# Another order of the work ahead of an attention loop: first maxima between left-over chunks, value tiles behind them

## The edit

PRE_ORDER writes out the order ahead of the loop: L is a left chunk, s a scan unit, v a value tile, t the turn of the left maxima. The ring ahead of the loop has four banks in place of two (left) and three (scans). ScalarE drains a value tile behind the copies of the scan unit that follows it in the order, and issues the loads of the query rows two scans later. The wait for the scan banks moves behind the ring products. The two transfers of the left rows are issued by SP, between its key loads for pair 1 and pair 2, in place of ScalarE. The products that keep TensorE warm around the turn write bank 0 in place of 4.

```diff
-TURN_LAG = 3
+PRE_ORDER = "LLvsLsLsstvsvsv"
...
-    jobs = [("left", 0, kc) for kc in range(NC)]
-    for n in range(NSCAN):
-        jobs.append(("scan", 0, n))
-        if n == TURN_LAG:
+    jobs, ahead = [], []
+    lefts, units = iter(range(NC)), iter([(0, 1), (2, 3), (4,), (5, 6), (7, 8), (9,)])
+    for token in PRE_ORDER:
+        ahead.append((token, len(jobs)))
+        if token == "L":
+            jobs.append(("left", 0, next(lefts)))
+        elif token == "s":
+            jobs += [("scan", 0, n) for n in next(units)]
+        elif token == "t":
             jobs.append(("turn_left", 0, 0))
...
-    return (5, 7, 6)[(j - FIRST_SCAN) % 3] if j >= FIRST_SCAN else (5, 7)[j % 2]
+    return (5, 7, 6, 4)[j % 4] if j < PRE else (5, 7, 6)[(j - PRE) % 3]
...  SP:
                 for part in range(3):
                     load_k(p, slice(0, S), part, k_loaded[p])
+                if p == 1:
+                    sp.wait_ge(ring_drained, drains(job_index("turn_left", 0)))
+                    for g in range(2):
+                        sp.dma_start(qop[64 * g:64 * g + SHIFT, :, LEFT:NQ],
+                                     left_rows[:, :].rearrange("a (b g n) -> a b g n", g=2, n=NLEFT)[:, :, g, :])\
+                          .then_inc(left_loaded, 16)
...  ScalarE:
-            drain_v(0)
...
-            for n in range(NSCAN):
+            QLOAD_AT = 2
+
+            def copy_scan(n):
                 act.wait_ge(scan_filled, n + 1)
+                if n == 0:
+                    act.wait_ge(lo_done, NC + 1)
                 if n >= SCAN_RING:
-                    act.wait_ge(ring_drained, drains(scans[n - SCAN_RING]))
+                    act.wait_ge(ring_drained, drains(job_index("scan", 0, n - SCAN_RING)))
                 act.activation(scan_in[:, n % SCAN_RING, :], scan_bank(n), ACT.Relu).then_inc(scan_copied, 1)
-                if n in beside_scan:
-                    drain_v(pre[beside_scan[n]][1])
...
+            made = taken = 0
+            for token, j in AHEAD:
+                if token == "v":
+                    made += 1
+                elif token == "s":
+                    first = JOBS[j][2]
+                    for n in range(first, first + (2 if SCANS[first][1] < 4 else 1)):
+                        copy_scan(n)
+                    while taken < made:
+                        drain_v(taken)
+                        taken += 1
+            while taken < made:
+                drain_v(taken)
+                taken += 1
...  TensorE:
                     for n in both:
                         ring_free(j + n - at)
-                        if n >= SCAN_BANKS:
-
-                            pe.wait_ge(scan_copied, n - SCAN_BANKS + 1)
+                        if same_bank_before(j + n - at) is None:
+
+                            pe.wait_ge(dve_drained, nth["k", BANK_OF_K.index(ring_bank(j + n - at))][1])
                     for n in both:
                         max_scores(ring(j + n - at), p, 2 * half, t + n - at).then_inc(ring_filled, 1)
+                    for n in both:
+                        if n >= SCAN_BANKS:
+
+                            pe.wait_ge(scan_copied, n - SCAN_BANKS + 1)
...
+            filled_v = 0
+            for token, j in AHEAD:
+                if token == "v":
+                    fill_pre(FIRST_V + filled_v)
+                    filled_v += 1
+                else:
+                    fill_ring(j)
+                    if token == "s" and JOBS[j][2] % 5 < 4:
+                        fill_ring(j + 1)
```

More of the change, by code:

```diff
@@ L158, in lay_out_loop @@
     assert not groups and seen["S"] == KPS * NSTEP and seen["A"] == NSTEP and seen["o"] == NP0
[L159 to L164, removed]
+    return jobs, ahead, pre, loop
+JOBS, AHEAD, PRE, LOOP_ORDER = lay_out_loop()
 SCALAR_KINDS = ("u",)
 def ring_bank(j):
-    return (5, 7, 6)[(j - FIRST_SCAN) % 3] if j >= FIRST_SCAN else (5, 7)[j % 2]
+    return (5, 7, 6, 4)[j % 4] if j < PRE else (5, 7, 6)[(j - PRE) % 3]
 def drained_by(j):
@@ L448, in build @@
                ("k", 3, 4, "dve"), ("v", 0, 3, "act")]
[L449 to L452, removed]
+        FIRST_V = len(pre) - 1
+        pre += [("v", c, 3, "act") for c in range(1, NC)]
         nth, seen = {}, {"act": 0, "dve": 0}
@@ L457, in build @@
         drained = {"act": act_drained, "dve": dve_drained}
+        BANK_OF_K = [pre[nth["k", c][0]][2] for c in range(NC)]
         def bank(kind, c):
@@ L482, in rows_of @@
             return slice(n, n + STRIDE * (PAIR - 1) + 1, STRIDE)
-        LEFT_AT = 6
         BUSY = [24, 0, 59]
@@ L776, in layer0_scalar @@
             act.wait_ge(vst_ones, 1)
-            drain_v(0)
-            scans = [j for j, job in enumerate(JOBS) if job[0] == "scan"]
-            for n in range(NSCAN):
+            QLOAD_AT = 2
+            def copy_scan(n):
                 act.wait_ge(scan_filled, n + 1)
+                if n == 0:
+                    act.wait_ge(lo_done, NC + 1)
                 if n >= SCAN_RING:
-                    act.wait_ge(ring_drained, drains(scans[n - SCAN_RING]))
+                    act.wait_ge(ring_drained, drains(job_index("scan", 0, n - SCAN_RING)))
                 act.activation(scan_in[:, n % SCAN_RING, :], scan_bank(n), ACT.Relu).then_inc(scan_copied, 1)
-                if n in beside_scan:
-                    drain_v(pre[beside_scan[n]][1])
-                if n == 0:
+                r = n - QLOAD_AT
+                if r == 0:
                     act.wait_ge(q_stored, 3 * 16)
[L791 to L798, removed]
+                if 0 <= r < NPROD:
+                    act.dma_start(qop[rows_of(SHIFT + r), 1:NP0, :], q_heads[Q_PART[r], :, 1:NP0, :]).then_inc(q_loaded, 16)
+            made = taken = 0
[12 more added lines that the diff above has]
+                taken += 1
             act.activation(warm_col[:, :], prm[:, 0:1], ACT.Exp).then_inc(exp_warm, 1)
@@ L913, in keep_warm @@
                 for _ in range(n):
-                    pe.matmul(ps[:, 4, :], ident_bf[:, :], partsK[:, 2, 0:CH], start=True, stop=True)
+                    pe.matmul(ps[:, 0, :], ident_bf[:, :], partsK[:, 2, 0:CH], start=True, stop=True)
             def fill_ring(j):
@@ L923, in fill_ring @@
                     if at < 2:
-                        pe.wait_ge(dve_drained, nth["k", 2 * at][1])
+                        pe.wait_ge(dve_drained, nth["k", BANK_OF_K.index(ring_bank(j))][1])
                     if at == 0:
@@ L948, in fill_ring @@
                         ring_free(j + n - at)
+                        if same_bank_before(j + n - at) is None:
+                            pe.wait_ge(dve_drained, nth["k", BANK_OF_K.index(ring_bank(j + n - at))][1])
+                    for n in both:
+                        max_scores(ring(j + n - at), p, 2 * half, t + n - at).then_inc(ring_filled, 1)
+                    for n in both:
                         if n >= SCAN_BANKS:
                             pe.wait_ge(scan_copied, n - SCAN_BANKS + 1)
-                    for n in both:
-                        max_scores(ring(j + n - at), p, 2 * half, t + n - at).then_inc(ring_filled, 1)
                     for n in both:
@@ L1045, in layer0_tensor @@
             keep_busy(pe, BUSY[0], 7)
-            lefts = [j for j in range(PRE) if JOBS[j][0] == "left"]
-            beside_left = range(FIRST_BESIDE - 1, FIRST_BESIDE)
-            for n in range(beside_left.start):
+            for n in range(FIRST_V):
                 if pre[n][0] == "q":
```

## The computation

```python
xn = _layernorm(x, axis=-1)
qkv = (xn @ W_qkv + b_qkv).reshape(B, S, 3, H, hd)
q, k, v = (qkv[:, :, 0], qkv[:, :, 1], qkv[:, :, 2])
attn = jnp.einsum('bqhd,bkhd->bhqk', q, k) / jnp.sqrt(jnp.asarray(hd, xn.dtype))
attn = jax.nn.softmax(attn, axis=-1)
attn_out = jnp.einsum('bhqk,bkhd->bqhd', attn, v).reshape(B, S, D)
```

## The kernel as it stood

| | before |
|---|---|
| time, median of 3 | 236.95 us (236.47 to 237.13) |
| profiled execution | 237.95 us, span of the slowest core 235.7 us |
| TensorE matmul (PE) busy | 212.3 us, 90% |
| VectorE (DVE) busy | 170.7 us, 72% |
| ScalarE (ACT) busy | 149.6 us, 63% |
| TensorE in 30.80 to 46.60 us | 11.35 busy of 15.80, granted clock 1.00 |
| TensorE in 66.00 to 100.00 us | 33.35 busy of 34.00 |

### One profiled run, no edit

One profiled execution on the slowest core, in us unless ns is written; L12 is line 12 of the kernel. 1 busy time (PEld: TensorE's weight loads), 2 busy tenths in 40 slices (PEclk: granted clock), 3 DMA queues, 4 the chain that ended last, 5 costly groups with the idle time before them and its releaser, 6 DMA issues.

```text
span 235.7 us, 5039 instructions; the slowest of 8 cores (233.1 to 235.7 us)
## 1 busy us (share of the span) xinstructions
PE 212.3 (90%) x1809; PEld 108.9 (46%) x1809; DVE 170.7 (72%) x450; ACT 149.6 (63%) x291; POOL 104.4 (44%) x174
## 2 busy tenths in 40 slices
PE   6289966899899999999999989999979989999993
PEld 6254523322323324325332322355729746768893
DVE  3796744489999789998999899755148355756772
ACT  4337444677596876785988688855552378665630
POOL 5035888899999945990000038003000022243320
PEclk9857999999999999999999999999999999999999
DMA  5960366665200059963000240000000000000000
GB/s 135 176 87 20 86 123 137 106 106 91 34 3 0 4 129 240 300 191 131 3 0 3 67 202 4 0 4 0 3 0 3 0 0 0 3 0 1 4 0 22
DMA packets 11926, 14.26 MB, mean 60 GB/s; under 512 B 2573, under 2 KB 10302, under 8 KB 11390
## 3 DMA queue, kind: packets, MB, share of 16 engines
q1 hardware_dynamic: 10546, 13.05, 24.1%
q10 hardware_dynamic: 1356, 0.90, 1.5%
HBM read 8.21 MB, written 0.40 MB: 36 GB/s over the span
## 4 chain that ended last, share of the span: by engine, by line
PE 71%; DVE 15%; ACT 6%; DMA 3%; issue 3%; SPq 0%; DVEq 0%; ACTq 0%
PE ps L1040 13%; DVE tile_max L1171 11%; PE ps L1028 8%; PE ps L896 7%; PE ps L1516 4%; DMA x_sb<-x_in 3%; PE ps L494 3%; PE ps L1499 3%; PE ps L892 3%; PE ps L976 3%; PE ps L1486 3%; PE ps L986 3%; PE ps L1006 3%; PE ps L930 2%; PE ps L870 2%
## 5 line engine op out<-in xcount | busy, mean ns | idle before, releaser
L814 ACT ACTIVATE probs<-ps 128x656 f32<-128x656 f32 x128 | 85.5, 717 | 29.2 <-PE ps L1028 28.4
L1171 DVE TENSOR_REDUCE tile_max<-ps 128x1 f32<-128x512 f32 x140 | 88.4, 684 | 6.8 <-PE ps L896 5.3
L1040 PE MATMUL ps<-probs,arena 128*9 128x328 f32 x512 | 47.5, 442 | 0.4 <-ACT probs L814 0.2
L1028 PE MATMUL ps<-qop,arena 64*128 64x328 bf16 x256 | 35.4, 305 | 1.4 <-ACT probs L814 1.1
L1428 POOL TENSOR_TENSOR rot_x<-rot_x,rinv 128x408 f32<-128x408 f32 x16 | 13.5, 868 | 49.3 <-DVE rinv L1642 49.3
L896 PE MATMUL ps<-arena,qop 64*128 64x512 bf16 x128 | 24.4, 379 | 5.1 <-DVE scan_max L1272 2.2
L1028 PEld LDWEIGHTS ps<-qop,arena 64*128 64x128 bf16 x256 | 11.7, 93 | 30.4 <-ACT probs L814 16.9
L690 POOL TENSOR_TENSOR partsK<-partsK,xqT 128x1024 f32<-128x1024 f32 x3 | 7.0, 2365 | 33.2 <-DMA partsK<-gate_rows 33.2
L1568 ACT ACTIVATE rot_x<-rot_x,nmax 128x204 f32<-128x204 f32 x32 | 14.5, 455 | 5.1 <-DVE nmax L1634 5.1
L896 PEld LDWEIGHTS ps<-arena,qop 64*128 64x128 bf16 x128 | 7.2, 93 | 21.8 <-DVE tile_max L1171 15.6
L1634 DVE CUSTOM_DVE_ANT_0 rot_x<-ps,masks 128x204 f32<-128x204 f32 x32 | 9.9, 367 | 7.3 <-PE ps L1486 7.3
(11 more groups left out here) (214 smaller groups left out, 373.6 us busy)
## 6 DMA issues: line engine op xcount, KB each, us to landing
arena<-partsK SPq DMA_DIRECT2D x42, 64.0 KB, 2.4
wqkv_sb<-wqkv_in SPq DMA_DIRECT2D x1, 1536.0 KB, 10.5
partsK<-gate_rows SPq DMA_DIRECT2D x1, 1536.0 KB, 7.5
w_in<-rot_x SPq DMA_DIRECT2D x2, 528.0 KB, 5.5
x_sb<-keep_in SPq DMA_DIRECT2D x1, 1056.0 KB, 10.3
x_sb<-x_in SPq DMA_DIRECT2D x4, 256.0 KB, 8.1
arena<-ones SPq DMA_DIRECT2D x2, 512.0 KB, 12.0
we_sb<-we_in SPq DMA_DIRECT2D x1, 512.0 KB
```

Of the source, the lines that this page charges most:

```text
L814: act.activation(probs[:, e % NPROBS, :, :], exp_ps[e % 2], ACT.Exp, scale=SC0).then_inc(probs_ready, 1)
L1028: mm = pe.matmul(exp_ps[e % 2][:, g, :], kop[rows, p, P * kt:P * (kt + 1)], qop[rows, p, :], start=True, stop=True)
L1040: mm = pe.matmul(av_ps[32 * j:32 * j + SUM, :], vst[:, KPS * kk + i, 2 * p + g, :], probs[:, (2 * s + i) % NPROBS, g, :], start=(kk == 0), ...
L1171: dve.tensor_reduce(to, ring(j), AX.X, ALU.max).then_inc(ring_drained, 1)
```

## A guess before measuring

The last ScalarE drain ahead of the loop was taken to bound the start: ending near 43.2 us, warm-up 43.3, turn 44.4, so 0.2 to 0.3 us gained with the loop unchanged. Forecast 236.6 us, range 235.5 to 237.5.

## Timing with the edit

The kernel now needs 0.86% more time.

The kernel after takes 239.36 us (median of 13 executions, 236.06 to 240.41), against 236.47 us for the kernel before, measured beside it. The medians are 1.2% apart; the ratio is 1.0086, with an interval of 1.0059 to 1.0114, so the kernel is slower by 0.9% or a little more. This ratio, and every later ratio and count of core spans but the first, leaves out executions in which a whole die ran long or that lie more than 1.5% above the fastest of their kernel: here four of 13, the profiled one (239.68 us) among them.

What follows compares the result with a forecast made beforehand.

Steps and rivals of the forecast that it cites:

- value tiles would be held by the order of ScalarE's drains: Ahead of the loop: tiles share one bank, each drained only behind the next scan copies, leaving 0.2 to 0.3 of 2.7 us.
- the sum: Ahead of the loop: first scan near 27.6, warm-up near 43.3, turn near 44.4 us; gain 0.2 to 0.3 us.
- idle time of TensorE costs only its own length: Ahead of the loop: waits entered as time only, products at row durations (value tile 1.1 us); no clock cost.
- the slowest core moves like the typical one: Whole kernel: unstated assumption; one walk of the order gave 236.6 us, with no separate term for differing cores.
- left rows in SP's queue cost nothing: SP's queue: later loads pushed back 2 to 4 us, but needed no earlier than 48 us, so no cost.
- The strongest way to the slower side: Recurrence's weights or left rows land late behind SP's wait, holding the loop 1 us: 238.0 us; chance of slower 0.17.

## Review

### Why the prediction was wrong

I had forecast 236.6 us, practically no change, with a chance of 0.17 for slower. The measured time is 239.36 us, a ratio of 1.0086. The main cause is TensorE's clock: TensorE now stands idle for 1.74 us ahead of value tile 2 and for 1.18 us ahead of tile 3. On some cores the granted clock then falls from 1.00 to 0.50 for about 10 us, which leaves them with a mean clock under 0.97; in 11 of 13 executions one to three of the eight cores had such a mean, and they end at 236.1 to 238.6 us instead of 233.6. With the first of these gaps filled by products whose results are discarded, and every wait kept, the kernel took 236.78 us (ratio 0.9995); with both filled, 236.46 us (0.9976). Neither had one of 64 core spans with a mean clock under 0.97. The unaltered change, run again beside the second of these, had five of 32 and took 238.31 us, though its ratio of 1.0043 (0.9985 to 1.0101) is no verdict by itself.

- **That value tiles would be held by the order of ScalarE's drains, and most of the gain lost there: right.** I expected the second tile drained about 3.7 us after its product began, and the loop some 0.2 to 0.3 us earlier for a first scan that starts over 3 us earlier. On core 7, which kept its clock, the first scan came 3.4 us sooner and the first scores 0.9 us sooner, counted from the first left chunk. From the first scan to the warm-up the sum had 15.7 us (27.6 to 43.3), and this core took 15.5 (25.37 to 40.86). With each tile drained as soon as it is made, which takes most of the wait away, the kernel took 234.05 us (0.9884). One row was misread, without consequence: the left-over chunks come every 1.64 us in the rows (three from 25.88 to 30.81 us), and about 1.35 us is their busy time alone.
- **That idle time of TensorE costs only its own length: the step that failed.** My sum contained both gaps and added them as time. It took every product's duration from rows at full clock, put the cost of a lower clock at nothing without a reason, and named no rival for it. On core 0 of the kernel after, a value tile took 2.07 us instead of 1.16, and the way from the same scan unit to the first scores 14.15 us instead of 10.41.
- **That the slowest core moves like the typical one, which the sum took for granted: failed with it.** Six of eight cores in the profile ended at 232.8 to 233.5 us. A loss of 3.7 us that hits 18 of 104 core spans touches 11 of 13 executions, because the slowest of eight counts. The typical core tells nothing of it: the core spans without such a fall had a median of 233.6 us, and those of the kernel before, beside the later runs, 233.8 us.
- **That the left rows in SP's queue cost nothing: right.** The runs with a gap filled, or with tiles drained at once, keep them there and lose the slowdown. On core 7 the first weights of the recurrence were issued at 39.3 us instead of 36.7, landed 2.1 us later and were not read before 46.6 us. With the left rows issued by ScalarE behind the last scan copy the kernel took 240.56 us (1.0155), more than the change; ScalarE then drained tile 2 later, which made TensorE's gap 1.05 us longer, and all eight cores of the profile lost clock for a time.
- **The strongest way to the slower side was named wrongly.** I named late transfers, for 238.0 us. The slowdown came, but not from the transfers behind SP's wait: from the first scores to the end core 7 takes 189.2 us before and 189.3 us after, and so does core 0, on which the clock had fallen.

One thing stays open. The kernel before has a gap of the same length: 1.72 us on its core 7, with TensorE busy for 1.28 us of the 3 us from 36 to 39 us. From its timeline and its windows:

```profile
37.83 0.61 PE L896 MATMUL ps<-arena,qop 64*128 64x512 bf16 x4 [1.72 <-DVE scan_max L1272]
```

```profile
36.00:39.00 3.00, 1.28 (x11) 0.67 (x10) 1.31 (x4) 1.50 (x3) 2.64 (x12) 1.00 0.61 137
```

Its clock stayed at 1.00 there, no core of its profile fell behind the warm-up, and none of its 152 compared core spans beside the experiments was under 0.97. So neither the length of one gap nor this busy share tells the two kernels apart. Which property of the work around the gap tips it was not isolated. What is shown is that the idle time in the change's own gaps does, since filling it ends the long falls.

That the cores of one execution differ, although they all run the same instructions, is in line with the Trainium skill, page "TensorE: Matmul & The Clock Gate", section "What's actually happening": the monitor behind the clock gate runs freely and does not start anew with the kernel, so that the moment at which the clock changes varies from run to run. The trace agrees as far as it goes: cores 0 and 7 had the same gap of 1.74 us, and only core 0 lost clock; no run here shows that the monitor is what makes the difference.

### What to carry to other kernels

When an order is rewritten, list TensorE's idle stretches as well as its end time, and treat a cluster of them as a risk of a half clock whose price comes on top of their length (here 3.7 us on top of 1.74 and 1.18 us). On eight cores a fall on about one core in six (18 of 104) raised the slowest one in 11 of 13 executions. In this kernel the drain that frees a bank belongs right where the tile is ready: moving each tile's drain ahead of the copies of the next scan unit turned a loss of 0.9% into a gain of 1.2%. To tell a wait's own cost from its cost through the clock, fill the wait with discarded products and keep everything else.

### What the runs showed of the hardware

- A fall of the granted clock was short or long according to the work behind it: with the gap ahead of tile 3 filled TensorE was busy for 3.00 of the 3.00 us from 38 to 41 us (mean granted clock 0.68), and a value tile at 40.30 us ran at full speed again (1.08 us). With it open, on core 0 of the kernel after, TensorE was busy for 3.58 of 4.80 us from 38.20 us, the granted clock stayed at 0.50, and it was still 0.54 on average from 43.00 to 48.40 us.
- At a granted clock of 0.50 a value tile of eight products took 2.07 us, against 1.16 us at 1.00.
- An idle gap of 1.72 us of TensorE left the clock of the kernel before alone, while one of 1.74 us after the change took it down on some cores and spared others.
- Issuing two small transfers (left rows, 0.2 KB each) took 1.49 us on ScalarE's queue, which held its next drain and lengthened TensorE's gap from 1.18 to 2.23 us.
